# Attention and mixture-of-experts block on one core: second deviations on ScalarE and VectorE, one-hot rows summed, last two tiles weighted on TensorE

### Which function is being tuned?

```python
def reference(x, mem, mask, wa, rg, rgb, rw1, rb1, rw2, rb2, sg, sgb, sw1, sb1, sw2, sb2):
    # attention: layernorm(x) against mem, masked softmax, read out of mem
    x = x + attention(layernorm(x), mem, mask)
    h = layernorm(x)                       # (h - mean) / sqrt(var + 1e-5)
    aff = sigmoid(h @ wa)                  # 16 experts
    p, i = top_k(aff, 2)
    combine = one_hot(i) weighted by p / sum(p)
    expert(e) = (gelu(h @ g[e] + gb[e]) * (h @ w1[e] + b1[e])) @ w2[e] + b2[e]
    return x + (h + sum of the shared experts + sum over routed experts of combine * expert)
```

### What was edited?

The second layernorm's 1/sqrt leaves POOL. ScalarE computes exp(-0.5 * ln(var + eps)), and VectorE refines that by one Newton step (three small operations). A table set that holds both functions is loaded ahead. VectorE adds the two one-hot rows of a token into one, and TensorE counts with one product where it had two. Two stay-warm products go, and the turn of the biases moves later. In the last stage tiles 6 and 7 are no longer weighted by ScalarE and VectorE: ScalarE writes share * identity into four 128x128 tiles during the second stage, TensorE multiplies them with the rows read back, in the PSUM place that holds the shared part, and VectorE adds the sum once.

```diff
-            def second_deviations(g):                       # POOL
-                a, b = SECOND_TOGETHER[g]
-                pool.wait_ge(aggr2_made, b)
-                pool.tensor_scalar(var_eps2[:, a:b], mean_var2[:, a:b, 1], EPS, None, ALU.add).then_inc(var_eps2_made, 1)
-                pool.wait_ge(var_eps2_made, g + 1)
-                pool.tensor_tensor(rstd2[:, a:b], var_eps2[:, a:b], power[:, a:b], ALU.pow).then_inc(rstd2_made, 1)
...
+            act.preload_act_table_set("natural_log_exp_and_others")
...
+            def second_deviations(g):                       # ScalarE, right ahead of normalise(0), (2), (4), (6)
+                a, b = SECOND_TOGETHER[g]
+                act.wait_ge(aggr2_made, b)
+                act.wait_ge(eps_made, 1)
+                act.activation(log_var[:, a:b], mean_var2[:, a:b, 1], ACT.Ln, bias=eps[:, 0:1]).then_inc(log_var_made, 1)
+                act.wait_ge(log_var_made, g + 1)
+                act.activation(raw_rstd[:, a:b], log_var[:, a:b], ACT.Exp, scale=-0.5).then_inc(raw_rstd_made, 1)
...
             def second_shift(g):                            # VectorE
                 a, b = SECOND_TOGETHER[g]
                 dve.wait_ge(aggr2_made, b)
+                dve.wait_ge(raw_rstd_made, g + 1)
+                dve.scalar_tensor_tensor(out=newton[:, 0, a:b], in0=mean_var2[:, a:b, 1], scalar=EPS, in1=raw_rstd[:, a:b],
+                                         op0=ALU.add, op1=ALU.mult).then_inc(newton_made, 1)
+                dve.wait_ge(newton_made, 2 * g + 1)
+                dve.scalar_tensor_tensor(out=newton[:, 1, a:b], in0=newton[:, 0, a:b], scalar=-0.5, in1=raw_rstd[:, a:b],
+                                         op0=ALU.mult, op1=ALU.mult).then_inc(newton_made, 1)
+                dve.wait_ge(newton_made, 2 * g + 2)
+                dve.scalar_tensor_tensor(out=rstd2[:, a:b], in0=newton[:, 1, a:b], scalar=1.5, in1=raw_rstd[:, a:b],
+                                         op0=ALU.add, op1=ALU.mult).then_inc(rstd2_made, 1)
                 dve.wait_ge(rstd2_made, g + 1)
...
+                dve.wait_ge(chosen_made, t + 1)             # end of choose(t)
+                dve.tensor_tensor(either[:, t, :], chosen[:, t, 0, :], chosen[:, t, 1, :],
+                                  ALU.add).then_inc(either_made, 1)
...
-                for k in range(K):                          # count(t); ranks(t) likewise
-                    mm = pe.matmul(bank[RANK_BANK][:, (t + 1) * E:(T + 1) * E], ones[:, :],
-                                   chosen[:, t:t + 1, k, :].broadcast_to([P, T - t, E]),
-                                   start=False, stop=True, skip_group_check=True)
+                return pe.matmul(bank[RANK_BANK][:, (t + 1) * E:(T + 1) * E], ones[:, :],
+                                 either[:, t:t + 1, :].broadcast_to([P, T - t, E]),
+                                 start=False, stop=True, skip_group_check=True)
...
             turn_probs(2)
-            stay_warm(1)
...
-            turn_biases()
             logits(2)
...
-            stay_warm(1)
             turn_probs(5)
+            turn_biases()
...
+            def weigh_results(t):                           # TensorE, t = 6, 7, after all shared products
+                pe.wait_ge(picked_in[t], 16)
+                for k in range(K):
+                    mm = pe.matmul(down_place(t), share_diag[:, t - (T - WEIGHTED), k, :], picked[:, t, k, :],
+                                   start=False, stop=True, skip_group_check=True)
                 if t % 2:
+                    mm.then_inc(weighted_made, 1)
...
+            def spread_share(i):                            # ScalarE, in steps 20 to 23 of the second stage
+                act.wait_ge(gate_step, 5)
+                act.mul(share_diag[:, i // K, i % K, :], ident[:, :],
+                        share[:, i % K, T - WEIGHTED + i // K:T - WEIGHTED + i // K + 1]).then_inc(diag_made, 1)
...
             add_picked(0)
             add_picked(1)
-            add_picked(2)
-            add_picked(3)
             add_shared(4)
             add_shared(5)
-            for t in range(4, T):
+            for t in range(2, T - WEIGHTED):
                 add_picked(t)
-            add_shared(6)
-            add_shared(7)
+            for t in range(T - WEIGHTED, T):
+                add_shared(t)                               # waits for weighted_made
```

More of the change, by code:

```diff
@@ L45, in xattn_moe @@
     OUT_RING = 8
-    SHARED_LAST = 2
+    WEIGHTED = 2
     SLOT_RING = E
@@ L82, in xattn_moe @@
         power = sb("power", [P, T])
+        eps = sb("eps", [P, 1])
         ones_row = sb("ones_row", [1, P], BF16)
@@ L122, in xattn_moe @@
         mean_var2 = sb("mean_var2", [P, T, 2])
-        var_eps2 = sb("var_eps2", [P, T])
+        log_var = sb("log_var", [P, T])
+        raw_rstd = sb("raw_rstd", [P, T])
+        newton = sb("newton", [P, 2, T])
         rstd2 = sb("rstd2", [P, T])
@@ L133, in xattn_moe @@
         chosen = sb("chosen", [P, T, K, E], BF16)
+        either = sb("either", [P, T, E], BF16)
         slot_part = sb("slot_part", [P, T, K, E])
@@ L146, in xattn_moe @@
         combine_t = sb("combine_t", [EA, N])
+        share_diag = sb("share_diag", [P, WEIGHTED, K, P])
         ends = sb("ends", [P, E])
@@ L226, in xattn_moe @@
         power_made = sem("power_made")
+        eps_made = sem("eps_made")
         var_eps_made = sem("var_eps_made")
@@ L242, in xattn_moe @@
         aggr2_made = sem("aggr2_made")
-        var_eps2_made = sem("var_eps2_made")
+        log_var_made = sem("log_var_made")
+        raw_rstd_made = sem("raw_rstd_made")
+        newton_made = sem("newton_made")
         rstd2_made = sem("rstd2_made")
@@ L254, in xattn_moe @@
         chosen_made = sem("chosen_made")
+        either_made = sem("either_made")
         ranks_made = sem("ranks_made")
@@ L266, in xattn_moe @@
         gate_step = sem("gate_step")
+        diag_made = sem("diag_made")
+        weighted_made = sem("weighted_made")
         combine_made = sem("combine_made")
@@ L388, in _ @@
             for t in range(T):
-                if t < T - SHARED_LAST:
+                if t < T - WEIGHTED:
                     sp.wait_ge(second_added, t + 1)
@@ L403, in _ @@
             pool.memset(power[:, :], -0.5).then_inc(power_made, 1)
+            pool.memset(eps[:, :], EPS).then_inc(eps_made, 1)
             pool.memset(shut_row[:, :, P:P + 1], ALL_SHUT).then_inc(sentinel_made, 1)
@@ L461, in _ @@
             pool.memset(combine[:, :, E:EA], 1.0).then_inc(combine_ones_made, 1)
-            second_deviations(0)
             pool.wait_ge(rows_token_made, 2)
@@ L466, in _ @@
             send_rows(0)
-            second_deviations(1)
             send_rows(1)
             send_rows(2)
-            second_deviations(2)
             send_rows(3)
             send_rows(4)
-            second_deviations(3)
             send_rows(5)
@@ L573, in count @@
                 pe.wait_ge(slot_part_made, t + 1)
-                for k in range(K):
-                    mm = pe.matmul(bank[RANK_BANK][:, (t + 1) * E:(T + 1) * E], ones[:, :],
-                                   chosen[:, t:t + 1, k, :].broadcast_to([P, T - t, E]),
-                                   start=False, stop=True, skip_group_check=True)
-                return mm
+                return pe.matmul(bank[RANK_BANK][:, (t + 1) * E:(T + 1) * E], ones[:, :],
+                                 either[:, t:t + 1, :].broadcast_to([P, T - t, E]),
+                                 start=False, stop=True, skip_group_check=True)
             def ranks(t):
@@ L582, in ranks @@
                     count(t - 1)
[L583 to L587, removed]
+                pe.wait_ge(either_made, t + 1)
+                pe.matmul(bank[RANK_BANK][:, t * E:(t + 1) * E], before[:, :], either[:, t, :],
+                          start=False, stop=True, skip_group_check=True).then_inc(ranks_made, 1)
             def shared_gate(i, c):
@@ L780, in shared_bias @@
                                start=False, stop=True, skip_group_check=True)
+                if t % 2 and t < T - WEIGHTED:
+                    mm.then_inc(shared_made, 1)
+            def weigh_results(t):
[3 more added lines that the diff above has]
+                                   start=False, stop=True, skip_group_check=True)
                 if t % 2:
-                    mm.then_inc(shared_made, 1)
+                    mm.then_inc(weighted_made, 1)
             pe.wait_ge(combine_made, 1)
@@ L802, in _ @@
                 shared_bias(t + 1)
+            pe.wait_ge(diag_made, WEIGHTED * K)
+            for t in range(T - WEIGHTED, T):
+                weigh_results(t)
         @block.scalar
@@ L860, in _ @@
             copy_inputs(5)
+            second_deviations(0)
             normalise(0)
@@ L873, in _ @@
             copy_inputs(7)
+            second_deviations(1)
             normalise(2)
@@ L882, in _ @@
             copy_h(5)
+            second_deviations(2)
```

(24 more changed lines are left out.)

### Where does the old version spend its time?

One profiled execution on the slowest core, in us unless ns is written; L12 is line 12 of the kernel. 1 busy time (PEld: TensorE's weight loads), 2 busy tenths in 40 slices (PEclk: granted clock), 3 DMA queues, 4 the chain that ended last, 5 costly groups with the idle time before them and its releaser, 6 DMA issues.

```text
span 119.4 us, 2522 instructions
## 1 busy us (share of the span) xinstructions
PE 109.1 (91%) x712; PEld 89.4 (75%) x712; DVE 74.3 (62%) x280; ACT 60.0 (50%) x164; POOL 58.0 (49%) x86
## 2 busy tenths in 40 slices
PE   6997999999899999899999999999999999999700
PEld 6996879878756554289999998999999997777400
DVE  0546769677874307138755554879998981225992
ACT  0413176468741574256666666666666665104420
POOL 7341343187787876003666666566666666300000
PEclk9999999999999999999999999999999999999985
DMA  2899999789997223489999999885010000039932
GB/s 88 270 308 232 200 201 207 211 263 301 347 330 263 93 96 112 121 248 248 305 313 349 303 323 290 245 274 172 17 42 6 3 0 0 6 110 348 379 129 88
DMA packets 24411, 23.42 MB, mean 196 GB/s; under 512 B 3217, under 2 KB 21837, under 8 KB 24398
## 3 DMA queue, kind: packets, MB, share of 16 engines
q1 hardware_dynamic: 20462, 16.83, 49.8%
q0 software_dynamic: 2256, 4.34, 9.8%
q10 hardware_dynamic: 1680, 2.10, 5.1%
HBM read 15.64 MB, written 9.57 MB: 211 GB/s over the span
## 4 chain that ended last, share of the span: by engine, by line
PE 57%; DMA 17%; POOL 7%; ACT 6%; issue 4%; DVE 4%; SPq 2%; DVEq 0%; POOLq 0%
PE bank L738 12%; PE bank L758 12%; PE bank L748 12%; PE bank L721 6%; POOL slots_dram L441 5%; DMA xs<-in_x_dram 5%; DMA slots_flat<-results_dram 5%; PE bank L509 3%; PE bank L520 3%; DMA results_dram<-r_out,dest 3%; PE bank L550 2%; DMA slots_dram<-rows,slot 2%; ACT rows L831 2%; DMA slots_flat<-slots_dram 2%; DVE acc L1300 2%
## 5 line engine op out<-in xcount | busy, mean ns | idle before, releaser
L481 POOL DMA_INDIRECT results_dram<-r_out,dest x31 | 30.5, 985 | 25.1 <-DVE dest L1255 13.7
L919 ACT COPY r_out<-bank 128x256 f32<-128x256 f32 x31 | 11.5, 372 | 16.0 <-PE bank L758 16.0
L441 POOL DMA_INDIRECT slots_dram<-rows,slot x16 | 15.9, 997 | 7.1 <-issue 6.0
L903 ACT COPY slots_t<-bank 128x256 f32<-128x256 f32 x31 | 11.7, 378 | 2.3 <-PE bank L721 2.3
L721 PE MATMUL bank<-ident,slots_flat 128*128 128x128 f32 x62 | 11.9, 274 | 0.5 <-DMA slots_flat<-slots_dram 0.5
L1246 DVE COPY w_now<-weights 128x770 f32 x15 | 11.6, 776 | 1.1 <-issue 0.4
L721 PEld LDWEIGHTS bank<-ident,slots_flat 128*128 128x128 f32 x62 | 8.5, 140 | 4.4 <-DMA slots_flat<-slots_dram 1.6
L609 PE MATMUL bank<-zeros 128*128 128x128 f32 x54 | 10.0, 336 | 1.1 <-DVE zeros L1031 1.1
L1235 DVE SCALAR_TENSOR_TENSOR r_yt<-bank,weights,r_gated 128x128 f32<-128x128 f32 x16 | 5.6, 350 | 8.3 <-PE bank L748 8.3
L609 PEld LDWEIGHTS bank<-zeros 128*128 128x128 f32 x54 | 9.0, 247 | 1.3 <-DVE zeros L1031 1.1
L738 PE MATMUL bank<-slots_t,weights 128*128 128x128 f32 x64 | 9.9, 277 | 0.0
(11 more groups left out here) (146 smaller groups left out, 226.5 us busy)
## 6 DMA issues: line engine op xcount, KB each, us to landing
slots_flat<-slots_dram SPq DMA_DIRECT2D x31, 136.0 KB, 3.7
slots_dram<-empty SPq DMA_DIRECT2D x1, 2176.0 KB, 12.7
weights<-in_L_ffn_rg_dram SPq DMA_DIRECT2D x16, 128.0 KB, 3.6
weights<-in_L_ffn_rw_dram SPq DMA_DIRECT2D x16, 128.0 KB, 3.7
weights<-in_L_ffn_rw_dram SPq DMA_DIRECT2D x8, 256.0 KB, 4.5
slots_flat<-results_dram SPq DMA_DIRECT2D x4, 256.0 KB, 5.0
slots_flat<-results_dram ACTq DMA_DIRECT2D x4, 256.0 KB, 5.3
out_dram<-acc SPq DMA_DIRECT2D x8, 128.0 KB, 2.0
```

Source lines behind the costliest of these rows:

```text
L441: pool.indirect_dma_start(out=slots_dram[:, :], out_offset=bass.IndirectOffsetOnAxis(ap=slot[:, t, k:k + 1], axis=0), in_=rows[:, t, :], i ...
L481: pool.indirect_dma_start(out=results_dram[:, :], out_offset=bass.IndirectOffsetOnAxis(ap=dest[:, c:c + 1], axis=0), in_=r_out[:, c % OUT_ ...
L903: act.copy(slots_t[:, c % 2, :, :].rearrange("p k s -> p (k s)"), bank[SLOT_BANK[c % 2]][:, 0:D]).then_inc(slots_copied, 1)
L919: act.copy(r_out[:, c % OUT_RING, :], bank[R_DOWN_BANK[c % 2]][:, 0:D]).then_inc(r_out_copied, 1)
```

### How fast was the old version?

| | |
|---|---|
| time, median of 3 | 121.1 us |
| profiled execution, its own time | 121.18 us |
| its span | 119.4 us |
| busy share of the span | PE 91%, DVE 62%, ACT 50%, POOL 49% |
| first scatter of rows starts, last one starts (L441) | 23.38 us, 46.13 us |
| scatters of rows, POOL (L441) | 16 of 0.96 us, with 0.30 us between neighbours |
| products of the rank table (L575, L585) | 32, weight load of one 101 or 102 ns |
| stay-warm products (L609), PE | 54 records, mean 336 ns |
| scatter of the last results lands, about | 105.16 us |
| granted TensorE clock, 100 to 112 us and 112 to 119.4 us | 1.00, 0.75 |

### What was predicted before the run?

The prediction took nearly always busy TensorE to bound most of the first stage and VectorE's additions the last, with the second unchanged: 121.1 - 0.7 (first stage) - 1.0 (last stage) = 119.4 us, range 118.3 to 120.8 us.

### What happened to the run time?

Change in run time: +2.3%.

The kernel became slower: 124.35 us against 121.1 us (medians of four runs each), ratio 1.023 with a 95% interval of 1.014 to 1.032. The forecast was 119.4 us, in a range of 118.3 to 120.8 us. The times of the changed kernel also lie further apart, 122.98 to 124.89 us where those of the kernel before span 121.0 to 121.33 us; the profiled execution is the shortest of the four.

A forecast was written before the change was run, and what follows sets the result against it.

The forecast's parts named there:

- POOL's pairs of deviations hold up the sends by about 1 us each, and little of it counts: First stage: without the last three pairs between sends, the last send ends about 2 to 3 us earlier; only 0.5 us counts.
- The 0.5 us that TensorE had waited for the first block of rows: End of first stage: TensorE waits 0.50 us for these rows, so 0.5 us was to come from earlier sends.
- The first stage gains 0.7 us net: First stage up to TensorE's second-stage products: 0.5 us from the sends plus 0.2 us net from TensorE itself.
- 0.2 us net: First stage, TensorE: some 2 us of products go, mostly inside chains through ScalarE and VectorE that get longer; net 0.2 us.
- The counter-scenario: First stage: ScalarE stands still for four rounds, copies wait, 2 us lost, slower clock: 121.8 us; slower by over 0.2%: 0.08.
- Two stay-warm products and sixteen rank products go, some 2 us of work: First stage, TensorE: sixteen rank products of about 0.1 us and two stay-warm products go, some 2 us, mostly within chains.
- The last stage ends 1.0 us earlier: VectorE-bound last stage: rows at 113.36 us, eight passes 1.99 us, additions 0.75 us; ends 116.1 us instead of 117.16 us.

### Why was the prediction wrong?

**The main cause.** The reciprocal square root of the second layernorm went from POOL to a round over two engines (logarithm and exponential on ScalarE, Newton step and shift on VectorE, normalising on ScalarE), and this round was put ahead of urgent work in both instruction streams. For the first pair of tiles VectorE stood still for 1.02 us and TensorE for 1.31 us, small gaps followed, and later TensorE's granted clock fell to 0.50 for 3.4 us. With the deviations alone moved the kernel took 124.25 us against 120.99 us; with them back on POOL and everything else changed it took 119.96 us. With the changed kernel's own operations, and only the first pair's shift and normalising placed behind the work that does not need them, it took 120.84 us against 120.81 us of the kernel before. So by the medians the order of the first pair, with the waits and the lower clock that follow from it, makes 3.2 of the 3.25 us lost. The added operations and the three other pairs are in the remaining 1.06 us to the kernel with the deviations on POOL, and what share each has there is not shown.

**Two costs in one.** TensorE lost time by standing still and by a lower clock. The stretch from the start of tile 1's logits to the first product of the second stage shows both, in the profiled execution of each kernel:

| kernel | stretch | TensorE's lower clock in it |
|---|---|---|
| before | 30.12 us (20.68 to 50.80) | none |
| the deviations back on POOL, all else changed | 30.49 us (20.02 to 50.51) | none |
| changed, the first pair's shift and normalising later | 30.95 us (20.00 to 50.95) | none |
| changed, seven more stay-warm products in the gaps | 31.85 us (19.88 to 51.73) | none |
| changed | 33.07 us (19.07 to 52.14) | 3.4 us at 0.50 |
| the deviations alone moved | 34.52 us (20.18 to 54.70) | 6.8 us at 0.50 |

With the gaps filled by useless products, and the clock at 1.00, 1.73 us of the changed kernel's 2.95 us are still lost: that is the waits and the longer chains. The other 1.22 us went with the lower clock, which can have cost at most 1.7 us there. The medians give the clock more: the kernel with the seven products is 0.63 us over the kernel before, the changed one 3.25 us (124.35 - 121.1), so 2.6 us went with the products. They come from different chips and spread by over 1 us, and not all of the 2.6 us can be the clock: one execution of the changed kernel took 124.13 us at a mean granted clock of 0.986, by which a span of 122.4 us gives up 1.7 us. So by this estimate either cost is of the order of 1 to 2 us, and the split is no closer than that.

**POOL's pairs of deviations hold up the sends by about 1 us each, and little of it counts.** The hold-up is in the rows, but what was forecast from it did not come. The last send was to start 2 to 3 us earlier and started 1.2 us later (47.32 us, not 46.13 us), since now its rows come later. The 0.5 us that TensorE had waited for the first block of rows are gone from the changed kernel, and gave nothing, because TensorE itself is done with the shared experts 1.8 us later (52.14 us, not 50.30 us). That the hold-up counts for little fits the kernel with POOL's pairs in place, which took 119.96 us; it was not tested by itself.

**The first stage gains 0.7 us net.** This is the step that failed. In place of 0.7 us gained, the first stage ended 1.3 us later in the profiled execution, and 2.95 us were lost in it from tile 1's logits on. The prediction weighed the round as work in a chain (0.2 us net, of which no row gave the terms) and of the four pairs looked closely only at the fourth, which is bound by ScalarE's copy of the last tile. It did not ask, for the first pair, what stands behind each of the two waits in its engine's stream. The trace of the kernel before had it: the logits of tile 1 were ready at 21.30 us and read by VectorE at 21.34 us, after it had waited 0.25 us for them, so there was no more than 0.25 us of slack at that place for an operation that waits for another engine. Before, POOL computed the root beside both streams, and it was ready at 20.68 us when VectorE's shift began at 20.94 us.

**The counter-scenario.** The prediction named this very mechanism as the way to the slower side: "ScalarE's order in the first stage", four rounds of about 1 us, 2 us lost, a slower clock for the last products, 121.8 us; and gave slower a chance of 0.08. The chance was much too small, the price too. The trace of the kernel before shows TensorE 92% busy from 10 to 22 us and 98% from 22 to 30 us at a clock of 1.00, and 54 records of products by zeros whose only use is to keep it busy. That they are there was a sign that the clock can be lost. The clock fell in the first stage and not only at the last products: in the profiled execution for 3.4 us, in the one with the deviations alone moved for 6.8 us (at most 3.4 us lost), and not at the same time in every execution. That is a part of why the times spread: four executions of one variant (the two stay-warm products put back) took 121.83 us at a mean granted clock of 1.000 and 126.95 us at 0.959. The Trainium skill, page "TensorE: Matmul & The Clock Gate", section "Part 1: The HAM clock gate", says that the array runs at half or at full rate, that the half rate is its state of rest and that activity releases it. By that rule, the trace agrees: the windows show 1.00 and 0.50, and filling the gaps with useless products brought three of four executions to 1.000.

**Two stay-warm products and sixteen rank products go, some 2 us of work.** They went and gave nothing that can be seen. With the deviations on POOL, and these products gone, TensorE is done with the shared experts 29.60 us after the start of tile 1's logits (50.51 - 0.89 - 20.02), where 29.62 us passed before (50.80 - 0.50 - 20.68). Putting the two stay-warm products back did not help either (124.41 us).

**No cost for switching tables.** The prediction left it out, and rightly: both kernels show two loads of 1.28 us, one at the start and one ahead of the first Gelu. The Trainium skill, page "ScalarE: Activation LUTs", section "Table sets: the hidden batching unit", states that one set holds both exp and ln. The trace agrees: no load lies between the logarithms and the exponentials.

**The last stage ends 1.0 us earlier.** Right in direction; the size fits, and is not settled. With the weighted last two tiles alone the eight passes took 1.96 us where 1.99 us was forecast, and the time fell by 1.3 us by the ratio, 0.5 us by the means and 0.2 us by the medians. From the start of the second stage's last copy to the end of the last addition 17.09 us passed before, and 16.74 us in the kernel with the deviations alone moved, which has the old last stage too; in six other profiled kernels with the new last stage it was 15.41 to 16.53 us, in the changed kernel itself 17.29 us. There the rows were read back later, TensorE had been idle for 1.39 us ahead of the passes, the mean granted clock from 112 us on was 0.76, and the passes took 2.55 us. So of the 1.0 us nothing was left in that execution, a second, smaller miss. The forecast took it that the clock would be held, and it was not.

What stays open: the second to fourth pairs were not moved out of the way, so how much of the 1.06 us between the kernel with one pair reordered (0.03 us over the kernel before) and the one with the deviations on POOL (1.03 us under it) is theirs was not measured. TensorE's gaps of 0.32 and 0.50 us near 30 us are there in the reordered kernel as in the changed one (0.32 and 0.51 us), and the clock fell behind them in the profiled execution of the one and not of the other. How the first pair's gap at 20.5 us bears on a fall at 31.5 us is therefore not shown, only that without it the clock held in seven of ten executions.

### What carries over to other kernels?

When an operation moves to another engine, ask of every engine that now waits what stands behind the wait in its stream, for each place where the operation is issued, and begin with the place where the rows show no slack. Moving a wait off one engine may only hand it to the next: with VectorE's end of the round alone put later the kernel took 123.91 us, with both ends 120.84 us. Where a kernel fills TensorE with useless products, price a gap on it with the clock as well as with its own length: with the deviations alone moved, a gap of 0.93 us was followed by 6.8 us at half the clock.

### What did the runs show of the hardware?

The clock fell after short idle times. In the kernel with the deviations alone moved, TensorE had been busy at full clock for most of the time up to 21.55 us, idled 0.93 us, was at 0.50 from about 23.6 us on and stayed there until 30.4 us (windows of 1 us: 0.81, then six of 0.50, then 0.78), although it was busy all through. In the changed kernel 1.31 us idle from 20.5 us on led to no fall for 10 us, and the fall came behind gaps of 0.32 and 0.51 us near 30 us. With the seven products put in, and gaps of 0.32 and 0.47 us, it did not come in the profiled execution, and with the first pair reordered, and gaps of 0.34, 0.32, 0.50 and 0.47 us, neither. Nor did it come after a gap of 0.78 us at 11 us in the kernel before, or of 1.05 us there in the kernel with VectorE's part of the round put later, whose clock fell only behind a gap of 1.50 us that ended at 24 us. So gaps of the same size may cost nothing or some microseconds, and no run here shows what decides it; the spread of the times is the sign of it.

One more number: in the changed kernel's first pair VectorE's operation began 0.53 us after ScalarE's exponential had ended (20.52 against 19.99 us); for the second pair it was 0.11 us (28.75 against 28.64 us). No run here explains the difference.
